# Graph attention on one core: the first join moved ahead, the low copy one comparison earlier, sums kept by tile

## The diff under test

It does five things.

- VectorE's join of a head's first half stands right behind the next head's first negative mask, two instructions ahead of the next positive mask, instead of behind that.
- ScalarE's low copy of the first half stands behind three of the six comparisons of segment 1, not four.
- The sums are numbered by tile: r is `2 * tile + sign`. So the negative mask is needed with the first matmul of segments 0 and 5, and banks 0 to 2 hold tiles 0 to 3 whole (and one sum of tile 4).
- After the last head the two halves of the tiles go through weighing, division, ELU and layer norm one after the other; ScalarE normalises six of the eight tiles and VectorE two.
- Most of the judging of the result's range (okt, judged) is done in segment 5 of the last head.

```diff
# ScalarE
                         for c in ACT_TILES:
-                            if s == 1 and n and c == 4:
+                            if s == 1 and n and c == 3:
                                 low_parts(n - 1, 0)
                             i = compare(n, s, c)
...
             low_parts(NHEADS - 1, 0)
+            negative_part(NHEADS - 1, 0, HALVES[0])
             low_parts(NHEADS - 1, 1)
-            negative_part(NHEADS - 1)
-            root(NB - 1)
+            negative_part(NHEADS - 1, 1, HALVES[1])
+            for k in range(2):
+                root(NB - 1, k, HALVES[k])
+                normalise(k, LAST_ACT[k])
# VectorE
                         if s == 1 and n:
-                            join(n - 1, 0)
                             join(n - 1, 1)
                         if n * NSEG + s + 1 < NHEADS * NSEG:
                             compare(n + (s + 1) // NSEG, (s + 1) % NSEG)
                         take_negative(n, s)
+                        if s == 0 and n:
+                            join(n - 1, 0)
                     if b < NB - 1 and s % 2 == 0:
                         cast_unit(UNITS + UPH * n + s // 2)
...
+                        if s == 5 and n == NHEADS - 1:
+                            judge_early()
...
             join(n, 0)
+            weigh(n, 0, cut[0], cut[1])
+            divide(n, 0, cut[0], cut[1])
+            add_elu(n, 0, cut[0], cut[1])
             join(n, 1)
-            weigh(n)
-            divide(n)
...
-            add_elu(n)
-            statistics(NB - 1, range(IBT))
-            normalise(NB - 1, range(IBT))
+            weigh(n, 1, cut[1], cut[2])
+            divide(n, 1, cut[1], cut[2])
+            statistics(NB - 1, range(cut[0], cut[1]))
+            add_elu(n, 1, cut[1], cut[2])
+            shifts(0)
+            statistics(NB - 1, range(cut[1], cut[2]), 1)
+            judge()
+            shifts(1)
# TensorE
                     def accumulate(c, r, first):
-                        sg, t = r // IBT, r % IBT
+                        sg, t = r % 2, r // 2
...
                     if s in (0, NSEG - 1):
+                        pe.wait_ge(neg_done, q + 1)
+                        pe.sem_inc(passed_pe, 1)
                         for bank in range(6):
-                            if bank == 2:
-                                pe.wait_ge(neg_done, q + 1)
-                                pe.sem_inc(passed_pe, 1)
                             if s == 0 and bank == 3:
                                 pe.wait_ge(evac_b, n + 1)
                                 pe.sem_inc(passed_pe, 1)
```

More of the change, by code:

```diff
@@ L413, in _ @@
                         load_y(b)
-            for t in range(NT - IBT, NT):
-                sp.wait_ge(y_normed, t + 1)
-                sp.dma_start(out_r[t], y[:, t % IBT]).then_inc(out_stored, 16)
+            by_act = by_dve = 0
+            for k in range(2):
+                for t in range(HALVES[k].start, HALVES[k].stop):
+                    if t in LAST_ACT[k]:
+                        by_act += 1
+                        sp.wait_ge(y_normed_act, by_act)
+                    else:
+                        by_dve += 1
+                        sp.wait_ge(y_normed, NT - IBT + by_dve)
+                    sp.dma_start(out_r[NT - IBT + t], y[:, t]).then_inc(out_stored, 16)
             sp.wait_ge(out_stored, 16 * NT)
@@ L771, in weigh @@
                 dve.wait_ge(evac_a, n + 2)
-                dve.wait_ge(evac_b, n + 2)
+                if t1 == IBT:
+                    dve.wait_ge(evac_b, n + 2)
                 dve.wait_ge(ac_ready, 1)
                 dve.tensor_tensor(r4, r4, fac, ALU.mult).then_inc(scaled, 1)
-                dve.wait_ge(scaled, n + 1)
-                dve.tensor_tensor(num, r4[:, 0], r4[:, 1], ALU.add).then_inc(added, 1)
-            def divide(n):
+                dve.wait_ge(scaled, n + part + 1)
+                dve.tensor_tensor(num[:, t0:t1], r4[:, :, 0], r4[:, :, 1], ALU.add).then_inc(added, 1)
@@ L779, in divide @@
+            def divide(n, part=0, t0=0, t1=IBT):
                 b, h = n // NH, n % NH
[L780 to L785, removed]
+                dve.wait_ge(added, n + part + 1)
+                dve.reciprocal(rec[:, t0:t1], num[:, t0:t1, D]).then_inc(rec_made, 1)
+                dve.tensor_scalar(okt[:, h, b * IBT + t0:b * IBT + t1], num[:, t0:t1, D], VSCALE * LEAST, None,
+                                  ALU.is_ge).then_inc(ok_made, 1)
+                dve.wait_ge(rec_made, n + part + 1)
+                dve.tensor_tensor(val[:, t0:t1], num[:, t0:t1, 0:D],
+                                  rec[:, t0:t1].unsqueeze(2).to_broadcast([P, t1 - t0, D]), ALU.mult
@@ L799, in statistics @@
-            def statistics(b, tiles):
-                dve.wait_ge(y_added, (b + 1) * NH)
+                dve.wait_ge(val_made, n + part + 1)
+                dve.scalar_tensor_tensor(yh, val[:, t0:t1], 0.0, yh, ALU.max, ALU.add).then_inc(y_half, 1)
+                dve.wait_ge(ex_made, n + part + 1)
+                dve.wait_ge(y_half, n + part + 1)
+                dve.scalar_tensor_tensor(yh, ex[:, t0:t1], -1.0, yh, ALU.add, ALU.add).then_inc(y_added, 1)
+            def statistics(b, tiles, part=0):
+                dve.wait_ge(y_added, (b + 1) * NH + part)
@@ L849, in _, with shifts @@
             n = NHEADS - 1
+            cut = [HALVES[k].start for k in range(2)] + [IBT]
+            def shifts(k):
+                t0, t1 = cut[k], cut[k + 1]
+                dve.wait_ge(y_std, NB + k)
+                dve.reciprocal(rstd[:, t0:t1], std[:, t0:t1]).then_inc(y_rstd, 1)
+                dve.wait_ge(y_rstd, NB + k)
+                dve.scalar_tensor_tensor(shift[:, t0:t1], mvs[:, t0:t1, 0], -1.0, rstd[:, t0:t1], ALU.mult, ALU.mult
+                                         ).then_inc(y_shift, 1)
+                for t in LAST_DVE[k]:
+                    dve.tensor_scalar(y[:, t, :], y[:, t, :], mvs[:, t, 0:1], rstd[:, t:t + 1],
+                                      ALU.subtract, ALU.mult).then_inc(y_normed, 1)
@@ L859, in _ @@
[L859 to L865, removed]
-            dve.tensor_scalar(bad[:, :], judged[:, 2:3], -1.0, 1.0, ALU.mult, ALU.add).then_inc(judge_step, 1)
```

72 lines of the change are left out of this document (47 added, 25 removed).

## The computation

```python
# x (6144, 512), adj (6144, 6144) int32 of 0 and 1; W (8, 512, 64), a1, a2 (8, 64)
h = jnp.einsum('ni,hif->hnf', x, W)
s1 = jnp.einsum('hnf,hf->hn', h, a1)
s2 = jnp.einsum('hnf,hf->hn', h, a2)
scores = leaky_relu(s1[:, :, None] + s2[:, None, :], negative_slope=0.2)
scores = where(adj[None] > 0, scores, -9e15)
att = softmax(scores, axis=-1)
out = jnp.einsum('hnm,hmf->hnf', att, h)          # per head, then the 8 heads side by side
x = layernorm(x + elu(out))
```

## The kernel as it stood

| | us |
|---|---|
| median of 3 runs (2742.5 to 2759.99) | 2753.17 |
| the profiled execution, its own time | 2745.39 |
| its span in the profile | 2743.6 |
| TensorE matmuls busy | 2497.9 (91% of the span) |
| VectorE busy | 2313.3 (84%) |
| ScalarE busy | 2170.0 (79%) |
| DMA: mean rate over the span | 169 GB/s |

### Profiler output for the unedited kernel

One profiled execution on the slowest core, in us unless ns is written; L12 is line 12 of the kernel. 1 busy time (PEld: TensorE's weight loads), 2 busy tenths in 40 slices (PEclk: granted clock), 3 DMA queues, 4 the chain that ended last, 5 costly groups with the idle time before them and its releaser, 6 DMA issues.

```text
span 2743.6 us, 88228 instructions
## 1 busy us (share of the span) xinstructions
PE 2497.9 (91%) x39896; PEld 2350.2 (86%) x39896; DVE 2313.3 (84%) x2219; ACT 2170.0 (79%) x2602; POOL 3.2 (0%) x18
## 2 busy tenths in 40 slices
PE   5999899999989999989999899899899999899996
PEld 2444689999989999989989899899899999899996
DVE  5676788888898888898888898889888888988886
ACT  1289888878778878778888888888788788788884
POOL 0000000000000000000000000000000000000000
PEclk9999999999989999989999999999999999999998
DMA  6588844456564355564356564446553545332110
GB/s 196 176 259 265 280 159 163 134 172 207 167 233 148 134 172 210 166 231 148 134 178 218 177 219 155 151 170 209 187 210 133 172 149 179 126 122 99 69 57 32
DMA packets 261105, 463.93 MB, mean 169 GB/s; under 512 B 14664, under 2 KB 186696, under 8 KB 242248
## 3 DMA queue, kind: packets, MB, share of 16 engines
q1 hardware_dynamic: 260688, 457.55, 49.1%
HBM read 387.71 MB, written 69.80 MB: 167 GB/s over the span
## 4 chain that ended last, share of the span: by engine, by line
PE 70%; ACT 16%; DVE 7%; issue 6%; DMA 1%; SPq 0%; DVEq 0%; ACTq 0%; PEldq 0%
PE ps L1042 62%; ACT shared L463 13%; PE ps L1014 4%; PE ps L950 2%; DVE z L765 1%; DVE shared L721 1%; PE ps L977 1%; DVE stats L802 1%; ACT z L538 1%; DMA z<-in_x_dram 1%; DVE shared L729 1%; ACT z L502 1%; ACT shared L502 1%; PE ps L964 1%; DVE shared L709 0%
## 5 line engine op out<-in xcount | busy, mean ns | idle before, releaser
L1042 PE MATMUL ps<-shared 128*128 128x130 f16 x36864 | 2209.1, 224 | 186.2 <-DVE z L765 172.6
L1042 PEld LDWEIGHTS ps<-shared 128*128 128x128 fp8e4 x36864 | 2182.6, 100 | 194.1 <-issue 194.1
L463 ACT ACTIVATE shared<-s1b,n 128x1024 int8<-128x1024 f32 x864 | 917.1, 1137 | 38.1 <-PE ps L1042 38.1
L463 ACT ACTIVATE shared<-z,n 128x1024 int8<-128x1024 f32 x864 | 915.5, 1137 | 38.6 <-PE ps L1042 38.6
L721 DVE TENSOR_TENSOR shared<-shared,adjt 128x2048 int32<-128x2048 int32 x288 | 659.4, 2290 | 243.9 <-ACT shared L463 243.9
L729 DVE TENSOR_TENSOR shared<-shared,adjt 128x2048 int32<-128x2048 int32 x288 | 658.3, 2286 | 0.0
L459 ACT CAST z<-ps 128x512 int32<-128x512 f32 x120 | 70.1, 584 | 322.0 <-PE ps L950 322.0
L709 DVE TENSOR_SCALAR shared<-s1b,sc 128x1024 int8<-128x1024 f32 x288 | 203.2, 748 | 35.3 <-PE ps L1042 35.3
L709 DVE TENSOR_SCALAR shared<-z,sc 128x1024 int8<-128x1024 f32 x288 | 203.2, 748 | 25.5 <-PE ps L1042 25.4
L617 DVE TENSOR_SCALAR adj_f<-adj_in 128x2048 uint8<-128x2048 int32 x144 | 175.9, 1222 | 14.2 <-PE ps L950 13.3
L1014 PE MATMUL ps<-shared 128*128 128x512 f32 x384 | 168.8, 596 | 0.0
(11 more groups left out here) (98 smaller groups left out, 618.9 us busy)
## 6 DMA issues: line engine op xcount, KB each, us to landing
shared<-v_scratch SPq DMA_DIRECT2D x144, 1040.0 KB, 8.3
adj_in<-in_adj_dram SPq DMA_DIRECT2D x144, 1024.0 KB, 6.7
adjt_scratch<-z SPq DMA_DIRECT2D x120, 256.0 KB, 6.4
adjt<-adjt_scratch SPq DMA_DIRECT2D x30, 1024.0 KB, 8.3
v_scratch<-z SPq DMA_DIRECT2D x12, 1040.0 KB, 6.0
z<-in_x_dram SPq DMA_DIRECT2D x48, 256.0 KB, 2.9
s1b<-negs_scratch SPq DMA_DIRECT2D x24, 512.0 KB, 6.4
z<-negs_scratch SPq DMA_DIRECT2D x24, 512.0 KB, 7.4
```

Of the source, the lines that this page charges most:

```text
L463: return act.activation(cmp_i8[s % 3][:, c * IB:(c + 1) * IB], s1b[n % 2], ACT.Sign, bias=n2[:, h, s * SEG + c:s * SEG + c + 1])
L1042: return pe.matmul(ps[:, r // PER_BANK, at:at + REG], m[:, c * IB + t * P:c * IB + (t + 1) * P], V[hp][:, s * SEG + c, sg], start=first, s ...
```

## Expected

TensorE's matmuls, standing for VectorE's join, were taken as the bound. Start 306.2, heads and edges to 2531.2, jumps 37.8, clock 12.6, end 18.3, 1.8 around gave 2602; 2606 us predicted, 2545 to 2645 (own mechanism 2575 to 2630).

## Measured

New time over old: 0.9622, so faster.

The changed kernel takes 2644.94 us (median of four runs, 2643.55 to 2647.18) against 2747.84 for the kernel before beside it (2740.66 to 2759.99). The ratio is 0.9622, with a 95% interval of 0.9582 to 0.9662: about 103 us are gained, and 39 us less than forecast.

A forecast was written before the change was run, and what follows sets the result against it.

The forecast's parts named there:

- The join: At a head's end: first join done 1.8 us ahead of TensorE's last matmul, so TensorE need not stand for it.
- The ring: Dependency loop through ScalarE, VectorE and TensorE: 45.9 us a head, 43.5 in the last block, 1.2 us wait at segment 5.
- A block edge: VectorE's layer norm between blocks: 8.2 us for each of five edges, bounds 0 and 9.4.
- The jump: TensorE's loop jumping back every second head: code arrives late, 2.1 + 1.0 us of waits, 37.8 us in all.
- The clock: TensorE's clock falling behind jump waits: half of 18 cases at 1.4 us, 12.6 us, bounds 0 and 49.
- Low copy and sums by tile: ScalarE's earlier copy, second join hidden by 0.6 us; renumbered sums, nothing either way apart from the earlier segment 5 wait.
- The end: From last matmul (T) to span's end: 18.3 us instead of 22.5, a gain of 4.2, bounds 0 and 8.
- The sum: Whole kernel: start, heads, edges, jumps, clock and end make a span of 2599.9 us, 2602 in time, 2606 predicted.
- The outer range: Whole kernel's time: 2545 to 2645 us, given 8 in 10.
- Code there at once: Rival at the loop's jumps: the code is already there, so no wait; 2551 us, chance 0.13.
- Joins late again: Rival at bank 3: engines 2 us later than walked, TensorE stands 1.4 us in 40 heads; 2658 us, chance 0.12.
- The clock as a whole: Rival in TensorE: short waits at segment 5 and jumps each bring the clock down; some 2840 us, chance 0.03.

The follow-up runs named there:

- e4_join_back: The changed kernel with the first join back at its old place, behind segment 1's positive mask: 2768.55 us, ratio 1.0082.
- e3_join_alone: The kernel before with only the first join moved behind the next head's first negative mask: 2617.51 us, ratio 0.9541.
- e1_straight: The changed kernel with TensorE's main loop written out over all 48 heads, so without jumps: 2555.96 us, ratio 0.9309.
- e10_copy4: The changed kernel, loop kept, with the low copy back behind four comparisons: 2629.91 us, ratio 0.9568.
- e2_before_straight: The kernel before with TensorE's main loop written out over all 48 heads: 2760.67 us, ratio 1.0040.
- e7_block_loop: The changed kernel with a loop body of eight heads, so 4 jumps in place of 22: 2567.31 us, ratio 0.9330.

## Afterwards

### Why the prediction was right or wrong

**The join: right.** It was the bound, and its move is the whole gain (e4_join_back). The low copy started 3.2 us ahead of the head's end (forecast 3.3) and the first join ended 1.2 us ahead of it (forecast 1.8). The second ended 3.6 us behind it (3.5), and TensorE never stood for it at bank 3.

**The ring: right.** 45.9 us were forecast, 46.04 measured; 43.5 and 43.77 in the last block. The wait ahead of segment 5 is on the negative mask: 1.2 us forecast, 0.99 in the row, and the head is 1.24 longer than the 44.80 of e3_join_alone. A block edge costs 6.4 to 8.0 us in e1_straight (its two heads less two plain ones; the most is 49.21 + 50.86 less twice 46.04, at the third block) where 8.2 were forecast. Without the jumps the forecast main loop is 2225 us (1836 + 348 + 41); e1_straight took 2229.1.

**The jump: the mechanism right, the term mis-sized.** This is the step that failed, and it makes nearly the whole miss. Forecast were 37.8 us of waits and 12.6 us of clock, together 50.4; the jumps cost 88.9 (2318.0 - 2229.1). Of the missing 38.5 us the two groups give the parts, in round numbers: waits 54 for 38, clock 38 for 13. (Together the groups show 92 us, 3 more than the main loop.)
- The wait was taken as 2.1 us and a second one of 1.0 at the 83rd matmul. It was 3.46 at once, and the second appeared in three jumps only, with 0.23 to 0.46 us. The sum took the second wait at every jump beside the clock; the runs show a long one only where the clock stays up. In e3_join_alone and e10_copy4 it did not fall behind three of the 22 jumps each, and there the second wait is 0.82 to 1.97 us; at their other jumps it is 0.61 at most. Head 22 of the kernel before, from which the 1.00 us was read, is such a place too.
- The upper bound, the 3.26 us that TensorE stood before, was no bound: the longest was 4.00. The trace of the kernel before could have told. TensorE stood longer than 3.26 us at five of its jumps (3.37 to 3.79 us, heads 8, 16, 24, 26 and 32), though the join was no later there, and at no odd head but those where the join itself is late. Written out (e2_before_straight), the even heads lose this. Head 8 before:

```profile
707.14 10.09 PE L1042 MATMUL ps<-shared 128*128 128x130 f16 x128 [3.70 <-DVE z L765]
```

- The four jumps at block starts were not counted, as VectorE would hold TensorE back there anyway. In e1_straight no such head waits at its start; in the change each stands 3.49 to 4.00 us. The two heads of those four edges take 409.3 us instead of 397.0: 12 us.
- The clock was taken to fall in half of 18 cases, at 1.4 us each. It fell behind all 22 jumps, 19 times more in all than without them, and each of these cost 2.0 us (38.4 / 19). About two thirds of the 38.5 us is this half, chosen for a wait between 1.00 and 3.26 us; with waits above 3 us the near row was the 3.26, after which the clock had fallen.

The Trainium skill (Runtime: NRT & Kernel Launch, Instruction fetch mechanics) has a taken branch outside the two resident pages wait for a transfer. The runs agree: without the branch the wait is gone (e1_straight), with four branches it is there four times (e7_block_loop), and the instruction queue moved 362 packets with 22 jumps, 326 in e7_block_loop and 316 in e1_straight, two to three more for each jump. That the jump makes the wait is shown; that the transfer fills it is not (see what stays open).

**Low copy and sums by tile: right in the sum, wrong in the sentence.** Both were costed at nothing by themselves, the copy as hidden by 0.6 us at the second join. There it is hidden. But it is also the ring's first link, and sums by tile are what closes the ring at segment 5's first matmul. The 1.2 us wait that the prediction summed is the price of these two edits: 32 us in the main loop of the change, about half of it the copy's place. The working held the ring of three comparisons and never asked what four would make of it.

**The end: 4.2 us forecast, 3.1 measured.** The parts that the prediction lists add up to 17.6, not to its 18.3; 19.4 was measured. The second division ended at T + 4.35 (2626.67) instead of T + 3.5, and from the last normalisation (2635.56) to the span's end it is 6.2 us instead of 5.5.

**The sum.** 38.5 for the jumps, 4.1 for the other heads and 1.1 for the end, less 1.9 for the loop's earlier start (304.29 for 306.2), make the 41.9 us between the spans, 2599.9 and 2641.8. The outer range (to 2645) held the median by its last 0.06 us, and that is luck: the range of the forecast's own mechanism, 2575 to 2630, did not hold it.

**What was to show it.** The join's wait gone, about 1 us ahead of segment 5 and 46 us a head are there; at odd heads nothing stands. But away from block edges segment 5 waits at odd heads only: at even ones the jump has already made TensorE late. And at even heads the wait is mostly not "issue"; it bears the name of a mask. A reader who took the row at its word would have moved the wrong instruction.

**The rivals.** (Their times are reckoned from 2602, without the 4 us added for the median.) Code there at once, 2551, is what e1_straight reached by taking the jumps out (2555.96), not the change. Joins late again, 2658, is near the time and is not what happened: no wait names a join but at block edges. The clock as a whole (2840) falls: 24 waits of 0.98 us left it at 1.00. The Trainium skill (TensorE: Matmul & The Clock Gate, A second HAM failure mode) tells of such short idles that make the clock swing; no run here agrees: in the change and in e1_straight the clock fell only behind waits of 2.0 us and more.

**What stays open:** why a jump takes 2.8 to 4.0 us. At head 14 the instruction queue moves a single packet of 16 KB between 979.5 and 984 us; it starts at 980.35, takes 1.08 us, and TensorE stands 2.2 us beyond its end. Such a packet by itself is no wait: at head 15, without a jump, one starts at 1031.1 and TensorE runs on. No run took the wait apart.

### What to carry to other kernels

A wait that is removed uncovers what ran beneath it: ask what else happens on that engine at that point, a jump of its program above all, and take the old wait neither as the new one's upper bound nor its clock as half spared. A releaser in the trace is only the event that ended last; ask whether the waiting instruction needs it, and compare the same place with and without the suspect. When a change brings several edits, walk the new ring once with each of them left out: here one edit held the gain, two took 32 us of it back, and cutting the ring elsewhere (the division) freed what was left.

### What was unexpected of the hardware

- A jump back in TensorE's program cost a wait of 2.8 to 4.0 us each time (e3_join_alone and the change), with the clock behind it about 4 us a jump (88.9 us for 22).
- The program written out over 48 heads ran without such waits: 0.6 us of "issue" in all in e1_straight, and fewer instruction transfers (316) than the loop (362).
- Waits of 1.0 us, one in nearly every head of e1_straight, left the clock at 1.00. Those of over 3 us at the jumps of the change took it to 0.50, all 22 of them; in e10_copy4, with waits of 3.0 to 3.8 us, 19 of 22 did.
- Where the clock stayed up behind a jump, TensorE stood a second time behind its 82nd matmul, for 0.8 to 2.0 us (three jumps each of e3_join_alone and e10_copy4). One of them, in e10_copy4:

```profile
400.59 4.86 PE L1098 MATMUL ps<-shared 128*128 128x130 f16 x82 [3.68 <-DVE shared L745]
407.42 2.79 PE L1098 MATMUL ps<-shared 128*128 128x130 f16 x46 [1.97 <-issue]
```
